# Reading the two flags of a nucleus search from the eight kept values instead of from a pass over the rows

### What is the reference?

```python
def _adj_from_feats(Xa, W1, W2, W3):
    Q = Xa @ W1
    K = Xa @ W3
    logits = Q @ W2 @ K.T / TAU
    idx = jnp.argsort(-logits, axis=1)
    vals = jnp.take_along_axis(logits, idx, axis=1)
    csum = jnp.cumsum(jax.nn.softmax(vals, axis=1), axis=1)
    k_i = jnp.sum(csum < P_NUC, axis=1) + 1
    ranks = jnp.arange(logits.shape[1])[None, :]
    keep_sorted = ranks < k_i[:, None]
    inv = jnp.argsort(idx, axis=1)
    keep = jnp.take_along_axis(keep_sorted, inv, axis=1)
    masked = jnp.where(keep, logits, -jnp.inf)
    return jax.nn.softmax(masked, axis=1)
...
for s in range(STEPS):
    A = _adj_from_feats(Xa, W1, W2, W3)
    Xf = Rf @ Xf
    Xb = Rb @ Xb
    Xa = A @ Xa
    Z = Z + (Xf @ U1[s] + Xb @ U2[s] + Xa @ U3[s])
```

### What was edited?

The pass at L1301 and its table `down_to` go. `threshold` keeps the running sum through the eighth value (`reach`) and counts, among the eight, those equal to `cut` (`equals`); 1354 is added to this count where the eighth value itself equals `cut`, because more equal ones may lie beyond it. The first flag is now `reach` below the goal, the second `equals` at least `quota`. Unused partitions of the last tile are left out by writing zeros first. What the flags lead to is as before.

```diff
@@ in threshold
                 for j in range(1, 8):
                     then(nc.vector.tensor_tensor(sum8[:, :, j], sum8[:, :, j - 1], top8[:, :, j], ALU.add))
 
+                then(nc.vector.tensor_copy(reach, sum8[:, :, 7]))
                 wide = [P, T, 8]
...
                 then(nc.vector.reciprocal(cut_inv, cut))
                 then(nc.vector.tensor_tensor(quota, quota, cut_inv, ALU.mult))
+
+                then(nc.vector.tensor_tensor(sum8, top8, cut.unsqueeze(2).broadcast_to(wide), ALU.is_equal))
+                then(nc.vector.reduce_sum(equals, sum8, AX_X))
+                then(nc.vector.scalar_tensor_tensor(out=equals, in0=sum8[:, :, 7], scalar=float(N), in1=equals,
+                                                    op0=ALU.mult, op1=ALU.add))
@@ in search
-                for t in range(T):
-                    r = ROWS[t]
-                    last = nc.vector.scalar_tensor_tensor(
-                        out=(junk, junk_a)[t % 2][0:r, :], in0=rows_b[0:r, t, :], scalar=cut[0:r, t:t + 1],
-                        in1=rows_b[0:r, t, :], op0=ALU.is_ge, op1=ALU.mult, accum_out=down_to[0:r, t:t + 1])
-                    link(last)
-                link(nc.vector.tensor_scalar(good, goal, 1 - 1e-6, None, ALU.mult))
-                link(nc.vector.tensor_tensor(good, down_to, good, ALU.is_lt))
-                link(nc.vector.reduce_max(flags[:, 0:1], good, AX_X))
-                link(nc.vector.tensor_tensor(good, goal, cut, ALU.add))
-                link(nc.vector.tensor_tensor(good, down_to, good, ALU.is_ge))
-                nc.vector.reduce_max(flags[:, 1:2], good, AX_X).then_inc(s_flags, 1)
+                link(nc.vector.tensor_scalar(above, goal, 1 - 1e-6, None, ALU.mult))
+                for part, held, limit, op in ((0, reach, above, ALU.is_lt), (1, equals, quota, ALU.is_ge)):
+                    link(nc.vector.memset(good, 0.0))
+                    nc.vector.tensor_tensor(good[:, 0:TL], held[:, 0:TL], limit[:, 0:TL], op)
+                    link(nc.vector.tensor_tensor(good[0:RL, TL:T], held[0:RL, TL:T], limit[0:RL, TL:T], op))
+                    last = nc.vector.reduce_max(flags[:, part:part + 1], good, AX_X)
+                    if part == 0:
+                        link(last)
+                last.then_inc(s_flags, 1)
                 dve.wait_ge(s_flags_all, s + 1)
```

More of the change, by code:

```diff
@@ L172, in graph_layers @@
         top, neg_top, total, goal, low, cand, mass, good = (table(T) for _ in range(8))
-        kept, kept_inv, above, cut, quota, down_to, cut_inv = (table(T) for _ in range(7))
+        kept, kept_inv, above, cut, quota, reach, cut_inv = (table(T) for _ in range(7))
         top8, sum8 = (table(8 * T).rearrange("p (t s) -> p t s", t=T) for _ in range(2))
         ratios, span0, target, signs, excess = table(max(FAST) * T), table(T), table(T), table(T), table(T)
+        equals = table(T)
         ones_row, flags, flags_all = table(1), table(2), table(2)
@@ L440, in _ @@
             for table_, value in ((row_sum, 1.0), (col_sum, 1.0), (total, 1.0), (mass, 0.0), (kept, 1.0),
-                                  (ones_row, 1.0), (top8, 1.0), (down_to, 1.0),
-                                  (signs, 0.0), (excess, 0.0)):
+                                  (ones_row, 1.0), (top8, 1.0), (signs, 0.0), (excess, 0.0)):
                 nc.gpsimd.memset(table_, value)
```

### Where does the old version spend its time?

One profiled execution on the slowest core, in us unless ns is written; L12 is line 12 of the kernel. 1 busy time (PEld: TensorE's weight loads), 2 busy tenths in 40 slices (PEclk: granted clock), 3 DMA queues, 4 the chain that ended last, 5 costly groups with the idle time before them and its releaser, 6 DMA issues.

```text
span 1899.1 us, 25037 instructions
## 1 busy us (share of the span) xinstructions
PE 1551.4 (82%) x10087; PEld 1168.0 (62%) x10087; DVE 1186.9 (63%) x1986; ACT 789.5 (42%) x1194; POOL 267.3 (14%) x234
## 2 busy tenths in 40 slices
PE   5979999869940000857999999999999999998998
PEld 5834476757310000746677786968777786866787
DVE  3234999952269998997555646465565646566481
ACT  4733112054457841654444444343434444344220
POOL 0010145256892000231000000000000000000001
PEclk8986999979855555878999999999999999999999
DMA  8200000120100000011351615344361525368000
GB/s 299 88 30 0 1 1 0 44 112 30 45 0 0 0 0 0 0 59 37 67 102 32 113 34 105 57 84 85 60 109 32 104 35 108 61 141 193 4 4 27
DMA packets 267591, 109.30 MB, mean 58 GB/s; under 512 B 248180, under 2 KB 259942, under 8 KB 266712
## 3 DMA queue, kind: packets, MB, share of 16 engines
q1 hardware_dynamic: 267480, 107.74, 25.6%
HBM read 36.33 MB, written 10.11 MB: 24 GB/s over the span
## 4 chain that ended last, share of the span: by engine, by line
PE 62%; issue 16%; DVE 12%; POOL 5%; ACT 3%; DMA 2%; SPq 0%; DVEq 0%; POOLq 0%; ACTq 0%
PE psum L663 26%; PE psum L729 17%; PE psum L522 8%; PE psum L610 3%; PE psum L528 3%; PE psum L586 2%; POOL slot_w L461 2%; DVE slot_u L1336 2%; DMA slot_b<-in_adj 2%; POOL slot_a L463 2%; DVE slot_p L1219 1%; POOL slot_a L462 1%; DVE slot_b L1351 1%; DVE slot_p L1257 1%; DVE slot_p L1301 1%
## 5 line engine op out<-in xcount | busy, mean ns | idle before, releaser
L729 PE MATMUL psum<-slot_h,slot_p 128*128 128x256 f16 (+2 forms) x2904 | 330.5, 272 | 1.3 <-DMA slot_p<-slot_r 1.3
L663 PE MATMUL psum<-slot_k,slot_v 128*128 128x512 f16 (+2 forms) x1584 | 317.9, 355 | 12.7 <-DVE slot_b L1463 6.9
L729 PEld LDWEIGHTS psum<-slot_h,slot_p 128*128 128x128 f16 (+2 forms) x2904 | 286.1, 99 | 36.1 <-DVE slot_x L1472 1.6
L618 PE MATMUL psum<-ident,slot_b 128*128 128x128 f32 (+3 forms) x242 | 37.4, 316 | 269.8 <-DVE slot_b L1351 269.8
L663 PEld LDWEIGHTS psum<-slot_k,slot_v 128*128 128x128 f16 (+1 forms) x1584 | 156.8, 99 | 156.3 <-DVE slot_b L1463 8.2
L1219 DVE SCALAR_TENSOR_TENSOR slot_p<-slot_b,small 128x1354 f32<-128x1354 f32 (+1 forms) x147 | 250.6, 1769 | 1.8 <-DVE small L1204 1.6
L1037 ACT ACTIVATE psum<-psum,small 128x1354 f32<-128x1354 f32 (+1 forms) x88 | 119.9, 1362 | 271.9 <-DVE small L1448 271.9
L618 PEld LDWEIGHTS psum<-ident,slot_b 128*128 128x128 f32 (+3 forms) x242 | 32.3, 165 | 275.8 <-DVE slot_b L1351 274.5
L663 PE MATMUL psum<-slot_t,slot_b 128*128 128x170 f16 x2304 | 175.5, 237 | 2.5 <-DVE slot_t L1415 2.5
L663 PEld LDWEIGHTS psum<-slot_t,slot_b 128*128 128x128 f16 x2304 | 172.9, 97 | 3.2 <-DVE slot_t L1415 2.8
L1444 DVE CUSTOM_DVE_ANT_0 psum<-psum,slot_a 128x1354 f32<-128x1354 f32 (+1 forms) x88 | 138.3, 1571 | 37.3 <-PE psum L663 37.3
(11 more groups left out here) (198 smaller groups left out, 2290.1 us busy)
## 6 DMA issues: line engine op xcount, KB each, us to landing
slot_a<-in_adj SPq DMA_DIRECT2D x1, 6770.0 KB
slot_b<-adj_transposed SPq DMA_DIRECT2D x10, 677.0 KB, 4.9
slot_b<-in_adj SPq DMA_DIRECT2D x2, 2708.0 KB, 15.4
adj_transposed<-slot_a SPq DMA_DIRECT2D x2, 2560.0 KB
slot_w<-in_L_gnn_Wout SPq DMA_DIRECT2D x8, 256.0 KB, 3.3
adj_transposed<-slot_a SPq DMA_DIRECT2D x1, 1650.0 KB
slot_u<-in_L_gnn_U SPq DMA_DIRECT2D x6, 256.0 KB, 6.4
slot_p<-slot_r SPq DMA_TRANSPOSE x88, 3.7
```

The costliest lines, as they stand in the source:

```text
L618: last = nc.tensor.transpose(bank(3 * (t % 2) + b)[0:ROWS[k], i * P:i * P + ROWS[t]], rows_b[0:ROWS[t], t, k * P:k * P + ROWS[k]], ident[0 ...
L663: last = nc.tensor.matmul(dst, lhs(pl), rhs(pr), start=(first and n == 0 and m == 0), stop=(final and n == len(pieces) - 1 and m == len(PA ...
L729: last = nc.tensor.matmul(dst, pT2[n % 2][0:ROWS[k], part, k, 0:ROWS[i]], vw[0:ROWS[k], other, k, :], start=(part == HI and k == 0 and oth ...
```

### How long did it take before?

| | |
|---|---|
| median of three executions | 1901.78 us (1901.36 to 1902.34) |
| the profiled execution: its own time / its span | 1900.87 us / 1899.1 us |
| busy: TensorE (PE), VectorE (DVE), ScalarE (ACT), GpSimd (POOL) | 1551.4, 1186.9, 789.5, 267.3 us |
| mean granted TensorE clock | 0.894 |

### Did it help?

Change in run time: +14.8%.

The changed kernel takes 2183.65 us (median of four executions, 2181.73 to 2185.74) against 1901.85 us before (four executions as well): 1.148 times as long (95% interval 1.146 to 1.150), some 282 us more. It was forecast to become faster.

The account below looks back on a forecast made before the run. VectorE was taken to bound the kernel around the flags; savings of 14.4 us in the first step and 16.9 us in the second, about 31 us, gave 1870.5 us. Predicted: 1870 us, range 1841 to 1885.

Parts of the forecast that it names:

- the way to a slower kernel: Sum through the eighth value just short of the goal in some row: fourteen or more halvings, some 300 us, about 2170 us.
- ties there as likeliest: Scan of ties in the second step alone, chance four in ten; no ties at all came next.
- the old flag had fired through rounding: Old flag's long rounded sum may have fired without equal values; new one staying quiet would return another 25 us: 1845 us.
- The dropped pass: Eleven VectorE passes a step ahead of the flags, about 18.4 us, less about 1.5 us of added operations: net 16.9 us.
- the forecast 31 us: Total saving on the path: 14.4 us in the first step plus 16.9 us in the second.
- The first step's gain: Ahead of the first step's flags: 16.9 us less about 2.5 us of waiting for GpSimd, so 14.4 us.
- The price of the ties: Second step's scan and marking: half of it, 25 us, on the path, the rest hidden behind TensorE and ScalarE.
- The forecast's other worry: First step: threshold exactly the eighth value fires the new flag; scan there costs about 20 us, 1890 us with both steps.

### Why was the prediction wrong?

**The main cause.** In the second step some rows have more equal values at the threshold than the eight can hold. The old pass summed all of them and found the goal reached; the sum through the eighth value stops short, so the first flag, "threshold outside the eight", now rises, and the search runs 14 further halvings and a second threshold, 303 us on VectorE while TensorE, ScalarE and GpSimd stand idle. With rows left out of the first flag whose seventh and eighth values both equal the threshold, the kernel took 1883.1 us instead of 2183.7 us; with twenty times the slack in the comparison it stayed at 2184.0 us, so rounding has no part in it.

**The step that failed.** The prediction gave the first flag no term in its sum. That the sum through the eighth value falls short in some row was named as the way to a slower kernel, with a chance of 0.05 and no reason for so low a chance; the question whether the old and the new test of the first flag are equivalent was not asked. Rounding apart, they differ just where a group of equal values reaches past the eighth. The price for this case was right: "some 300 us" and "about 2170 us" were forecast, 303 us and 2183.7 us came. The trace of before held the warning: the scan of ties ran on all eleven tiles of the second step. The prediction took ties there as likeliest, but followed them to the second flag alone, and kept open that the old flag had fired through rounding. They are real: worked through from the reference's inputs, 28 rows of that step have equal entries to drop, and in five rows eleven equal values reach past the eighth. The change itself adds 1354 to the count of equal values where the eighth equals the threshold, because more may lie beyond it; the same thought applies to the sum through the eighth.

**What it got right.** In the second step VectorE bounds the kernel around the flags: GpSimd had been free for 152 us there, and the 303 us that VectorE added moved the end by their whole length. The dropped pass was worth what was forecast: from the last search for the eight largest values to the loaded flags the second step took 17.2 us less (9.42 against 26.65 us), and 16.9 us were forecast. With the first flag mended, 17.5 us of the forecast 31 us came (1883.1 against 1900.6 us); 10 us of what is missing are the first step's.

**The first step's gain was mis-sized:** 14.4 us were forecast, 4.4 us came. The forecast read GpSimd's 14.5 us of idle time before the reduction as time in which it was ready. It was not: part of that wait hid a preparation. After the change the flags were there at 370.0 us, GpSimd's last addition ended at 375.3 us, and the reduction began at 384.9 us, 9.6 us later and with no wait shown. With another reduction placed 36 us ahead, the one of the flags still began 9.9 us after the last addition and the time stayed (1881.8 against 1883.1 us); so this is paid at each change from additions to the reduction. The Trainium skill (GPSIMD Engine Reference, section Instruction dispatch) says that the first call to a freshly loaded kernel pays about 6 us with no visible instruction. The 5.8 us ahead of the added reduction agree; the 9.6 to 10.6 us ahead of the flags', over all runs of the change, are longer. Those fell into the reload of the adjacency matrix (6.8 MB, the DMA engines 99% busy), while no DMA packet moved ahead of the added reduction; whether that load is the reason was not tried.

**The price of the ties was nearly right:** 25 us were estimated for what the scan and marking of one step cost, half of them being hidden, and without them the kernel took 28.4 us less (1854.7 against 1883.1 us). The forecast's other worry, a scan in the first step through a threshold at exactly the eighth value, did not come about (its price, 1890 us in all, lay outside the stated range up to 1885 us).

**The clock is not a cause.** The mean granted clock of TensorE fell from 0.894 to 0.841, mainly because the mean now takes in the 305 us of search, in which TensorE had nothing to do and was granted 0.50, its lower level of 1.2 GHz. From the second step's first scan to the end the two traces take the same time: the scan came 280.9 us later and the end 280.8 us later.

### What carries over to other kernels?

When a test that steers a branch is replaced by a cheaper one, first look for the data on which the two differ, and price the branch: here the change gained 22 us up to the second step's flags and lost 303 us of search behind them. A path that runs in the trace of before, such as the handling of ties, tells which data the kernel really meets. Idle time ahead of an instruction that ends with a late input is not proof that the engine was ready all along: once the input comes sooner, a hidden preparation can show.

### What did the runs show of the hardware that was not expected?

GpSimd needed 5.8 to 10.6 us between an ordinary addition and a reduction over the partitions that takes 0.37 us, and 7.5 us back to additions; the profile books both as idle with "issue". With two reductions among the additions both paid, 5.8 and 9.9 us. In the kernel before this lay wholly behind VectorE's pass, and GpSimd's 14.5 us of idle time read as a wait for VectorE.
